# Moving SyncE's stores and loads in the max and Chebyshev stages of a four-block graph kernel

## Chip, cores and metric

The kernel runs on one core of a Trainium2 chip. The metric is device time in microseconds. Engines: PE is TensorE, DVE is VectorE, ACT is ScalarE, POOL is GpSimd and SP is SyncE, which here only waits for semaphores and issues DMAs.

## The reference

50,000 nodes with 96 channels, 25,000 edges sorted by destination. Four graph blocks follow each other, each added to its input and normalised over the channels:

```python
edge_index = jnp.stack([src, dst])
x = _layernorm(x + _L0_gnn_ref(x, ...))          # GIN: sum over edges, two layers
x = _layernorm(x + _L1_gnn_ref(x, edge_index))   # 16 hops of a normalised sum
x = _layernorm(x + _L2_gnn_ref(x, ...))          # twice: max over edges, then leaky relu
x = _layernorm(x + _L3_gnn_ref(x, ...))          # Chebyshev filters of 2, 3, 4 terms, softmax mix, batch norm
```

The change lies in the third and fourth block. Their cores are

```python
def _egnn_conv(x, src, dst, edge_attr, W_msg, W_edge, W_root, b):
    msg = x[src] @ W_msg + edge_attr @ W_edge
    agg = jax.ops.segment_max(msg, dst, num_segments=x.shape[0])
    agg = jnp.where(jnp.isneginf(agg), 0.0, agg)
    return agg + x @ W_root + b
...
def prop(h):
    return jax.ops.segment_sum(wn[:, None] * h[row], col, num_segments=n)
...
Tx1 = prop(Tx0)
out = out + Tx1 @ w[1]
for k in range(2, K):
    Tx2 = 2.0 * prop(Tx1) - Tx0
    out = out + Tx2 @ w[k]
    Tx0, Tx1 = (Tx1, Tx2)
```

## The kernel before

Edges are cut into GROUPS = 49 groups of 512, nodes into 98 tiles of 512. A pass over the edges goes group by group: GpSimd gathers 4 x 128 rows of a table in DRAM (gather_group, line 796, with a ring of 7 buffers G), TensorE turns them so that channels lie on partitions (turn, or turn_add with weights), VectorE scans along the edges (a running sum, or a running maximum, that restarts at each new destination), TensorE turns the result back (back), and VectorE writes the group's new rows. SyncE stores them into the table that the next pass gathers from, so each pass starts only once the last store of the one before has landed.

The passes are SUM0, HOP1 to HOP16, MAX1, MAX2, CHEB1, CHEB2, CHEB3, and then a final pass over nodes and groups. Nothing reorders work: each engine executes a list written out by hand, as loops over a step number s in which a helper for group s, s-1, s-2 and so on is called. Waits are on semaphores that count finished groups; a wait in an engine's list holds up everything behind it on that engine. A semaphore is shared in turn by several stages (m_leaky goes on with the count of ycd, m_copied with xcop_n, m_xd with kept).

The edit touches four loops of SyncE.

**MAX1.** TensorE adds the edge term (add_edges, 1166) to the gathered rows (turn_add, 1172), VectorE takes the running maximum and m_out (2085) adds the root term r_ld, applies the leaky relu and signals m_leaky. ScalarE copies the turned rows (m_copy, 1495), TensorE multiplies (m_mix, 1184), and ScalarE's parts (1479) puts messages and root terms into m_rm, two buffers. SyncE: e_load (607) loads edge attributes, r_load (601) root terms, m_store (612) stores two tables.

**MAX2.** m_out (lines 2092, 2103, 2104) also adds the state. ScalarE's m_sums (1511) and m_squares (1522) and VectorE's m_mean (2106) and m_x3 (2111) normalise; m_scaled (1530) makes the scaled rows, m_copy the turned rows in mT, two buffers. x3_store (632) and xT_store (636) store them. ScalarE's and VectorE's order in a step:

```python
for s in range(GROUPS + 5):          # ScalarE
    m_copy(1, s - 4); m_scaled(s - 3); m_squares(s - 2); m_sums(s - 1)
for s in range(GROUPS + 3):          # VectorE
    scan(MAX2, s); m_mean(s - 2); m_out(1, s - 1); m_x3(s - 3)
```

(the bounds on the group number are left out). m_copy of group g waits until xT_store(g-2) has landed. r_load for the count m waits for m_leaky to reach m-2.

**CHEB2.** TensorE turns group s+1, computes features(s-2) (1212: x_l, u1_l and the fresh us against folded weights) and turns group s back. VectorE writes q_rows (2156) and u_rows (2137). SyncE stores them (q_store 659, u_store 654), loads node factors (nd_load 669), stores the features that ScalarE's f_keep (1549) copied (f_store 701), and loads x and u1 for the features (x_loads 686: lines 696 and 697), three buffers each; x_loads of group g waits until the features of group g-3 are done.

**CHEB3.** TensorE's features4 (1227) and h_turn (1241), VectorE's h_top, h_weigh and h_join, ScalarE's h_raise, h_scaled and h_sums (1571). SyncE: nd_load, x_loads, f_load (705), h_store (724).

Of the kernel before, what the change touches and what calls it, by code (L numbers as in the profile page):

```python
# [17 lines left out]
GROUPS = -(-E // GRP)  # L18
# [65 lines left out]
def v3(ap, w=C):  # L84
    return ap.rearrange("p (q c) -> p q c", c=w)
# [10 lines left out]
def slot_rows(tab, base, g):  # L96

    return tab[base + g * GRP:base + (g + 1) * GRP, :].rearrange("(p q) c -> p q c", p=P)
# [19 lines left out]
def build(nc, t):  # L118
    ctx = ExitStack()
    with ctx:  # L120
# [191 lines left out]
        def at(name, v):  # L312

            return base.get(name, 0) + v
# [46 lines left out]
        def landed(eng, sems, n, each=16):  # L361

            for j, s in enumerate(sems):
                eng.wait_ge(S[s], at(s, each * len(range(j, n, len(sems)))))
# [16 lines left out]
        for chain in ((("sqd", BOTH), ("l_sq", GROUPS), ("m_sq", GROUPS), ("z_sq", BOTH)),  # L381
                      (("xturned", BOTH), ("l_t", GROUPS), ("m_t", 2 * GROUPS), ("h_t", GROUPS)),
                      (("xcop_n", TILES), ("l_c", GROUPS), ("m_copied", 2 * GROUPS), ("h_T", GROUPS)),
                      (("xcop_s", GROUPS), ("l_x2", GROUPS), ("m_x3", GROUPS), ("h_made", GROUPS)),
                      (("zed", GROUPS), ("l_m", GROUPS), ("m_mm", GROUPS), ("f_mixed", GROUPS), ("z_mixed", BOTH)),
                      (("w1d", BOTH), ("l_e", GROUPS), ("m_ev", GROUPS), ("f_out", GROUPS), ("z_relu", BOTH)),
                      (("ycd", BOTH), ("m_leaky", 2 * GROUPS), ("h_mixed", GROUPS)),
                      (("relud", BOTH), ("m_sum", GROUPS), ("h_top", GROUPS)),
                      (("gout", BOTH), ("m_mean", GROUPS), ("h_w", GROUPS), ("z_out", BOTH)),
                      (("kept", 16), ("m_xd", GROUPS), ("h_t2", GROUPS)),  # L390
                      (("acop", len(CHUNKS)), ("h_exp", GROUPS)),
                      (("hot", Q * GROUPS), ("bins_hot", Q * GROUPS), ("q_made", 2 * Q * GROUPS)),
                      (("histed", Q * GROUPS), ("bins_in", Q * GROUPS), ("u_made", 3 * GROUPS)),
                      (("map_dve", 3), ("dis_dve", 2), ("bn_dve", 2)),
                      (("map_pe", 2), ("bn_act", 1))):
            for (old, left), (name, _) in zip(chain, chain[1:]):
                goes_on(name, old, left)
# [22 lines left out]
        def _(sp):  # L420
# [180 lines left out]
            def r_load(n, g):  # L601
                m = n * GROUPS + g
                if m - 2 > 0:
                    sp.wait_ge(S["m_leaky"], at("m_leaky", m - 2))
                D(v3(r_ld[m % 3]), slot_rows(r_tab, 0, g)).then_inc(S[rld[m % 3]], 16)

            def e_load(n, g):
                m = n * GROUPS + g
                sp.wait_ge(S["taken"], quarters(turn_no(MAX1, 0) + m - 3))
                D(e_ld[m % 3][0:32, :], t["edge_t"][:, g * GRP:(g + 1) * GRP]).then_inc(S[eld[m % 3]], 16)  # L610

            def m_store(g):
                sp.wait_ge(S["m_ev"], at("m_ev", g + 1))
                x = GROUPS + g
                rm = v3(m_rm[x % 2], 2 * C)
                D(slot_rows(m_tab[1], NP, g), rm[:, :, C:2 * C]).then_inc(S[rm_st[x % 2]], 16)
                D(slot_rows(r_tab, 0, g), rm[:, :, 0:C]).then_inc(S[rm_st[x % 2]], 16)
# [3 lines left out]
            for g in range(3):  # L621
                e_load(0, g)
                r_load(0, g)
            for s in range(GROUPS + 4):
                if s + 3 < GROUPS:
                    e_load(0, s + 3)
                    r_load(0, s + 3)
                if s >= 4:
                    m_store(s - 4)
            landed(sp, rm_st, 2 * GROUPS, 32)  # L630

            def x3_store(g):
                sp.wait_ge(S["m_xd"], at("m_xd", g + 1))
                D(slot_rows(xd_tab, NP, g), v3(m_c[g % 2])).then_inc(S[xd_st[g % 2]], 16)

            def xT_store(g):
                sp.wait_ge(S["m_copied"], at("m_copied", GROUPS + g + 1))
                D(xT_d[:, g * GRP:(g + 1) * GRP], mT[g % 2][0:C, :]).then_inc(S[xT_st[g % 2]], 16)

            for g in range(3):  # L640
                e_load(1, g)
                r_load(1, g)
            for s in range(GROUPS + 5):
                if s + 3 < GROUPS:
                    e_load(1, s + 3)
                    r_load(1, s + 3)
                if 4 <= s < GROUPS + 4:
                    x3_store(s - 4)
                if s >= 5:
                    xT_store(s - 5)  # L650
            landed(sp, xT_st, GROUPS)


            def u_store(n, g):
                m = n * GROUPS + g
                sp.wait_ge(S["u_made"], at("u_made", m + 1))
                D(uT_d[n][:, g * GRP:(g + 1) * GRP], us[m % 4][0:C, :]).then_inc(S[u_st[m % 4]], 16)

            def q_store(n, g):
                m = n * GROUPS + g  # L660
                if g < LAST:
                    sp.wait_ge(S["q_made"], at("q_made", quarters(m)))
                    D(slot_rows(q_tab[n], 0, g), v3(q_st[m % 3])).then_inc(S[qst[m % 3]], 16)
                    return
                for q in range(Q):
                    sp.wait_ge(S["q_made"], at("q_made", quarters(m, q)))
                    D(slot_part(q_tab[n], 0, g, q), q_st[m % 3][:, q * C:(q + 1) * C]).then_inc(S[qst[m % 3]], 16)

            def nd_load(i):

                if i < 3:
                    sp.wait_ge(S["scanned"], quarters(turn_no(MAX2, LAST)))
                if i - 2 > 0:
                    sp.wait_ge(S["u_made"], at("u_made", i - 2))
                g = i % GROUPS
                D(nd_l[i % 3][0:C, :], diss_d[g * GRP:(g + 1) * GRP].partition_broadcast(C)).then_inc(S[nld[i % 3]], 16)
# [9 lines left out]
            def x_loads(n, g):  # L686

                m = n * GROUPS + g
                if n == 0:
                    if g - 2 > 0:  # L690
                        sp.wait_ge(S["f_mixed"], at("f_mixed", g - 2))
                else:
                    sp.wait_ge(S["f_mixed"], at("f_mixed", GROUPS))
                    if g - 2 > 0:
                        sp.wait_ge(S["h_mixed"], at("h_mixed", g - 2))
                D(x_l[m % 3][0:C, :], xT_d[:, g * GRP:(g + 1) * GRP]).then_inc(S[fld[m % 3]], 16)
                D(u1_l[m % 3][0:C, :], uT_d[0][:, g * GRP:(g + 1) * GRP]).then_inc(S[fld[m % 3]], 16)
                if n == 1:
                    D(u2_l[m % 3][0:C, :], uT_d[1][:, g * GRP:(g + 1) * GRP]).then_inc(S[fld[m % 3]], 16)

            def f_store(g):
                sp.wait_ge(S["f_out"], at("f_out", g + 1))
                D(slot_rows(f23_d, 0, g), v3(f_l[g % 3], 2 * C)).then_inc(S[f_st[g % 3]], 16)

            def f_load(g):
                if g - 2 > 0:
                    sp.wait_ge(S["h_made"], at("h_made", g - 2))
                D(v3(f_l[g % 3], 2 * C), slot_rows(f23_d, 0, g)).then_inc(S[frd[g % 3]], 16)

            for g in range(3):  # L710
                x_loads(0, g)
            for s in range(GROUPS + 3):
                if s < GROUPS:
                    q_store(1, s)
                    nd_load(GROUPS + s + 3)
                    u_store(1, s)
                if s >= 3:
                    f_store(s - 3)
                    if s < GROUPS:
                        x_loads(0, s)  # L720
            landed(sp, f_st, GROUPS)
            landed(sp, u_st, 2 * GROUPS)

            def h_store(g):
                sp.wait_ge(S["h_T"], at("h_T", g + 1))
                D(hTs_d[:, g * GRP:(g + 1) * GRP], hT_s[g % 2][0:C, :]).then_inc(S[hT_st[g % 2]], 16)

            for g in range(3):
                x_loads(1, g)
                f_load(g)  # L730
            for s in range(GROUPS + 7):
                if s + 3 < GROUPS:
                    nd_load(2 * GROUPS + s + 3)
                if 3 <= s < GROUPS:
                    x_loads(1, s)
                if 6 <= s < GROUPS + 3:
                    f_load(s - 3)
                if s >= 7:
                    h_store(s - 7)


            sp.wait_ge(S["os_x3"], 16 * TILES)
# [1562 lines left out]
```

## Time and profile before

| | us |
|---|---|
| three runs | 7732.61, 7752.73, 7759.28 (median 7752.73) |
| the profiled execution | 7730.04 |
| its span | 7728.3 |
| PE busy | 4929.2 (64%) |
| POOL busy | 4673.5 (60%) |
| DVE busy | 4249.6 (55%) |
| ACT busy | 3058.1 (40%) |
| longest share of the chain that ended last | POOL gathers (L789), 40% |
| mean granted TensorE clock | 0.643 of 2.4 GHz |

Busy times overlap, so they don't add up to the span. The chain is the sequence of waits that ended last, followed back from the last instruction. The granted clock is 1.00 at 2.4 GHz and 0.50 at 1.2 GHz; a value between is a mean over the stretch. SyncE's instructions are DMA issues and are not counted as busy.

### The profile page before, as it was taken

How to read it: one execution, taken by the hardware profiler on the slowest of the kernel's cores; microseconds unless marked ns; L12 is line 12 of the kernel's file. 1: busy time of each engine (PE TensorE's matmuls, PEld its weight loads, DVE VectorE, ACT ScalarE, POOL GpSimd, SP SyncE). 2: the span in 40 equal slices, each digit the busy share in tenths (PEclk: the TensorE clock that was granted, in tenths of full speed). 3: DMA queues.
4: the chain of work that ended last, by engine and by line, in shares of the span. 5: the costliest groups of instructions: out<-in, count | busy, mean ns of one | idle time of the engine just before them, and what ended most of it. 6: DMA issues, size and time to landing. Idle time of an engine off the chain costs nothing.

```text
span 7728.3 us, 88317 instructions
## 1 busy us (share of the span) xinstructions
PE 4929.2 (64%) x24060; PEld 4030.6 (52%) x24060; DVE 4249.6 (55%) x8612; ACT 3058.1 (40%) x10993; POOL 4673.5 (60%) x4718
## 2 busy tenths in 40 slices
PE   4899886666666666666666633478654257887552
PEld 2687634555555555555555522366433247886452
DVE  4544487676667666666766644454433443375331
ACT  1443323454445444545544422452344001134562
POOL 7243377777777777777777777767531675461027
PEclk7876696666656666666666655578755557676555
DMA  3742245555555555555555544455422456675441
GB/s 102 217 123 78 69 121 131 143 153 144 144 143 154 141 144 144 152 143 143 153 143 141 140 114 110 118 143 149 117 80 74 135 160 193 185 221 159 158 134 52
DMA packets 862680, 1056.15 MB, mean 137 GB/s; under 512 B 334282, under 2 KB 691926, under 8 KB 862097
## 3 DMA queue, kind: packets, MB, share of 16 engines
q1 hardware_dynamic: 711666, 821.68, 33.1%
q0 software_dynamic: 150528, 228.82, 15.4%
q8 instruction: 204, 3.34, 0.2%
q14 instruction: 282, 2.31, 0.1%
HBM read 598.71 MB, written 454.11 MB: 136 GB/s over the span
## 4 chain that ended last, share of the span: by engine, by line
POOL 42%; issue 17%; PE 9%; DMA 8%; DVE 4%; ACT 4%; SPq 1%; DVEq 0%; POOLq 0%; ACTq 0%
POOL G L789 40%; PE ps L1238 3%; POOL out L852 2%; DMA x<-x_tab 2%; DMA xT_d<-W 2%; PE ps L1275 1%; DMA x<-u1T_d 1%; DMA r_tab<-W 1%; ACT spare L1526 1%; ACT W L1535 1%; ACT spare L1519 1%; PE ps L1012 1%; PE ps L999 1%; ACT x L1596 1%; DMA G<-hop_tab,dst_i 1%
## 5 line engine op out<-in xcount | busy, mean ns | idle before, releaser
L971 PE MATMUL ps<-ident,G 128*96 128x128 f32 x3724 | 886.8, 381 | 1773.7 <-DMA G<-hop_tab,dst_i 803.7
L789 POOL DMA_INDIRECT G<-hop_tab,hop_i x1568 | 1559.8, 995 | 631.5 <-issue 475.0
L789 POOL DMA_INDIRECT G<-hop_tab,dst_i x1568 | 1554.9, 992 | 569.4 <-issue 490.0
L971 PEld LDWEIGHTS ps<-ident,G 128*96 128x96 f32 x3724 | 546.6, 171 | 1970.0 <-DMA G<-hop_tab,dst_i 890.7
L1793 DVE TENSOR_TENSOR_SCAN sc<-keep,sc,ps 96x512 f32<-96x512 uint8 (+1 forms) x985 | 1194.9, 1213 | 639.9 <-issue 413.9
L1342 ACT ACTIVATE x<-x,w_hop 128x96 f32<-128x96 f32 x2940 | 860.4, 362 | 1302.1 <-DVE x L1812 1300.4
L980 PE MATMUL ps<-ident,sc 96*128 96x96 f32 x3920 | 729.0, 327 | 98.6 <-DVE sc L1793 86.9
L980 PEld LDWEIGHTS ps<-ident,sc 96*128 96x128 f32 x3920 | 631.4, 202 | 169.4 <-issue 136.4
L999 PE MATMUL ps<-ident,x 128*96 128x128 f32 x1960 | 451.2, 389 | 243.5 <-ACT W L1502 217.6
L789 POOL DMA_INDIRECT G<-q_tab,src_i x392 | 407.0, 1038 | 314.3 <-PE ps L971 134.8
L789 POOL DMA_INDIRECT G<-m_tab,hop_i x392 | 373.0, 952 | 353.0 <-PE ps L1176 179.1
L1006 PE MATMUL ps<-wrm,x 97*128 97x96 f32 x3136 | 543.9, 348 | 1.8 <-ACT x L1349 1.7
L1006 PEld LDWEIGHTS ps<-wrm,x 97*128 97x128 f32 x3136 | 532.8, 264 | 3.9 <-ACT x L1349 2.9
L999 PEld LDWEIGHTS ps<-ident,x 128*96 128x96 f32 x1960 | 354.6, 187 | 320.7 <-issue 262.2
L1812 DVE TENSOR_TENSOR x<-ps,x 128x384 f32<-128x384 f32 (+1 forms) x832 | 426.0, 512 | 170.4 <-issue 108.0
L852 POOL DMA_INDIRECT out<-x x196 | 196.6, 1003 | 533.5 <-DMA out<-x 474.7
L1275 PE MATMUL ps<-pmat,x 96*128 96x96 f32 x1176 | 296.6, 434 | 274.6 <-ACT x L1596 273.1
L1826 DVE TENSOR_SCALAR x<-ps 128x384 f32<-128x384 f32 x196 | 109.2, 557 | 607.1 <-PE ps L1006 607.1
L789 POOL DMA_INDIRECT G<-aug,src_i x196 | 185.1, 944 | 417.3 <-PE ps L888 212.1
L1275 PEld LDWEIGHTS ps<-pmat,x 96*128 96x128 f32 x1176 | 261.6, 328 | 309.7 <-ACT x L1596 301.5
L1802 DVE TENSOR_TENSOR x<-x 128x384 f32<-128x384 f32 x735 | 401.2, 546 | 26.6 <-DMA x<-b_tab 26.3
L1050 PE MATMUL ps<-x 97*128 97x291 f32 x784 | 374.6, 624 | 7.9 <-DVE x L1827 7.9
(284 smaller groups left out, 9930.7 us busy)
## 6 DMA issues: line engine op xcount, KB each, us to landing
hop_tab<-x SPq DMA_DIRECT2D x867, 192.0 KB, 2.6
x<-b_tab SPq DMA_DIRECT2D x784, 192.0 KB, 3.3
m_tab<-x SPq DMA_DIRECT2D x196, 192.0 KB
x<-in_x SPq DMA_DIRECT2D x148, 192.0 KB, 3.9
x<-diss_d SPq DMA_DIRECT2D x147, 192.0 KB, 3.3
G<-hop_tab,hop_i POOLq DMA_INDIRECT x1568, 2.9
G<-hop_tab,dst_i POOLq DMA_INDIRECT x1568, 3.2
aug<-x SPq DMA_DIRECT2D x98, 196.0 KB, 3.2
```

Source lines behind the costliest of these rows:

```text
L789: pl.indirect_dma_start(out, None, table, bass.IndirectOffsetOnAxis(ap=idx[:, col:col + 1], axis=0)).then_inc(S[s], 16)
L852: pl.indirect_dma_start(t["out"], bass.IndirectOffsetOnAxis(ap=put_i[:, col:col + 1], axis=0), z_s[g % R][:, q * C:(q + 1) * C], None, bou ...
L971: ins = TP(pin_of(m, qs)[0:C, blk(q)], G[:, g % R, q * C:(q + 1) * C], ident[:, :])
L980: ins = TP(pout_of(m, qs)[:, q * C:(q + 1) * C], sc[m % 3][0:C, blk(q)], ident[0:C, 0:C])
L999: ins = TP(out[0:C, blk(q)], src[:, q * C:(q + 1) * C], ident[:, :])
L1006: ins = MM(OB[1 + b][:, q * C:(q + 1) * C], lhs[0:C + 1, blk(q)], w[:, b * C:(b + 1) * C], start=True, stop=True, skip_group_check=True)
L1050: ins = MM(OB[1 + q % 2][:, 0:FW], oT3[0:C + 1, blk(q)], w_feat[0], start=True, stop=True)
L1275: ins = MM(bank[m % 4][:, q * C:(q + 1) * C], z_r[m % 3][0:C, blk(q)], pmat[:, :], start=True, stop=True, skip_group_check=True)
L1342: ins = A(state_q(g, q), pre[(m - GROUPS) % 3][:, q * C:(q + 1) * C], ACT.Copy, scale=w_hop[:, col:col + 1])
L1793: V.tensor_tensor_scan(sc[m % 3][0:C, lo:hi], (keep if mask is None else mask)[0:C, at_], pin_of(m, qs)[0:C, lo:hi], start, *ops).then_inc ...
L1802: TT(pre[m % 3], state(g), b_ld[m % 5], ALU.add).then_inc(S["pred"], 1)
L1812: TT(row[:, at_], pout_of(m, qs)[:, at_], row[:, at_], ALU.add).then_inc(S["lifted"], len(qs))
```

## The change

In MAX1 and MAX2 the stores of a step (m_store; x3_store and xT_store) are issued one step sooner and ahead of r_load, and r_load is called for the same group one step later, for group s+2 instead of s+3, as the last of its step. In CHEB2 x_loads is called two steps sooner and ahead of f_store, and f_store one step sooner. In CHEB3 x_loads, f_load and h_store are each called one step sooner. The loops are one step shorter. No helper is changed.

```diff
@@ -621,12 +621,13 @@
             for g in range(3):
                 e_load(0, g)
                 r_load(0, g)
-            for s in range(GROUPS + 4):
+            for s in range(GROUPS + 3):
                 if s + 3 < GROUPS:
                     e_load(0, s + 3)
-                    r_load(0, s + 3)
-                if s >= 4:
-                    m_store(s - 4)
+                if s >= 3:
+                    m_store(s - 3)
+                if 3 <= s + 2 < GROUPS:
+                    r_load(0, s + 2)
             landed(sp, rm_st, 2 * GROUPS, 32)
@@ -640,14 +641,15 @@
-            for s in range(GROUPS + 5):
+            for s in range(GROUPS + 4):
                 if s + 3 < GROUPS:
                     e_load(1, s + 3)
-                    r_load(1, s + 3)
-                if 4 <= s < GROUPS + 4:
-                    x3_store(s - 4)
-                if s >= 5:
-                    xT_store(s - 5)
+                if 3 <= s < GROUPS + 3:
+                    x3_store(s - 3)
+                if s >= 4:
+                    xT_store(s - 4)
+                if 3 <= s + 2 < GROUPS:
+                    r_load(1, s + 2)
             landed(sp, xT_st, GROUPS)
@@ -709,15 +711,15 @@
-            for s in range(GROUPS + 3):
+            for s in range(GROUPS + 2):
                 if s < GROUPS:
                     q_store(1, s)
                     nd_load(GROUPS + s + 3)
                     u_store(1, s)
-                if s >= 3:
-                    f_store(s - 3)
-                    if s < GROUPS:
-                        x_loads(0, s)
+                if 3 <= s + 2 < GROUPS:
+                    x_loads(0, s + 2)
+                if s >= 2:
+                    f_store(s - 2)
@@ -728,15 +730,15 @@
-            for s in range(GROUPS + 7):
+            for s in range(GROUPS + 6):
                 if s + 3 < GROUPS:
                     nd_load(2 * GROUPS + s + 3)
-                if 3 <= s < GROUPS:
-                    x_loads(1, s)
-                if 6 <= s < GROUPS + 3:
-                    f_load(s - 3)
-                if s >= 7:
-                    h_store(s - 7)
+                if 3 <= s + 1 < GROUPS:
+                    x_loads(1, s + 1)
+                if 3 <= s - 2 < GROUPS:
+                    f_load(s - 2)
+                if s >= 6:
+                    h_store(s - 6)
```

How SyncE's list reads at the start of MAX2's stores. L634 is x3_store (L635 in the change), L638 xT_store (L639), L605 r_load, L610 e_load; the names in brackets are the semaphores waited for (kept is m_xd, xcop_n is m_copied, ycd is m_leaky). Before:

```order
L634 DMA xd_tab<-W 128x384 [waits kept]
L610 DMA x<-in_edge_t 32x512 [waits taken]
L605 DMA x<-r_tab 128x384 [waits ycd]
L634 DMA xd_tab<-W 128x384 [waits kept]
L638 DMA xT_d<-W 96x512 [waits xcop_n]
L610 DMA x<-in_edge_t 32x512 [waits taken]
```

With the change:

```order
L635 DMA xd_tab<-W 128x384 [waits kept]
L605 DMA x<-r_tab 128x384 [waits ycd]
L610 DMA x<-in_edge_t 32x512 [waits taken]
L635 DMA xd_tab<-W 128x384 [waits kept]
L639 DMA xT_d<-W 96x512 [waits xcop_n]
L605 DMA x<-r_tab 128x384 [waits ycd]
```

The wait for ycd (m_leaky) of a step now stands behind the step's stores instead of ahead of them.

SyncE's list at the first x_loads inside CHEB2's loop. L663 is q_store (L665), L676 nd_load (L678), L657 u_store (L659), L703 f_store (L705), L696 and L697 x_loads (L698 and L699); zed is f_mixed, w1d is f_out. Before, from the fourth q_store on:

```order
L663 DMA q_tab<-x 128x384 [waits hot]
L676 DMA x<-diss_d 96x512 [waits histed]
L657 DMA u2T_d<-x 96x512 [waits histed]
L703 DMA f_d<-x 128x768 [waits w1d]
L696 DMA x<-xT_d 96x512 [waits zed]
L697 DMA x<-u1T_d 96x512
```

With the change, from the second q_store on:

```order
L665 DMA q_tab<-x 128x384 [waits hot]
L678 DMA x<-diss_d 96x512 [waits histed]
L659 DMA u2T_d<-x 96x512 [waits histed]
L698 DMA x<-xT_d 96x512 [waits zed]
L699 DMA x<-u1T_d 96x512
L665 DMA q_tab<-x 128x384 [waits hot]
L678 DMA x<-diss_d 96x512 [waits histed]
L659 DMA u2T_d<-x 96x512 [waits histed]
L698 DMA x<-xT_d 96x512 [waits zed]
L699 DMA x<-u1T_d 96x512
L705 DMA f_d<-x 128x768 [waits w1d]
```

The loads of a group stand two q_stores sooner, and ahead of f_store.

## Rows read from the trace of the kernel before

**Rows 1.** Windows: stretch, us, busy PE PEld DVE ACT POOL, PEclk, DMA, GB/s

```profile
5207.00:5490.00 283.00, 235.70 (x1276) 176.13 (x1276) 117.55 (x147) 66.00 (x147) 188.88 (x199) 0.89 0.58 150
5490.00:6012.00 522.00, 267.98 (x881) 166.88 (x880) 205.62 (x493) 217.91 (x1078) 184.68 (x195) 0.51 0.28 80
6283.00:6700.00 417.00, 325.25 (x1558) 316.38 (x1559) 138.78 (x153) 41.31 (x96) 215.62 (x212) 0.68 0.60 187
6700.00:7095.00 395.00, 332.84 (x1972) 314.75 (x1970) 266.48 (x598) 126.47 (x446) 191.43 (x181) 0.69 0.69 194
```

**Rows 2.** Chain that ended last, one step of MAX2 (start us, us, what)

```profile
5766.65 0.34 SPq L605
...
5767.51 3.51 DMA xT_d<-W
...
5771.57 1.17 ACT W L1535 x4
...
5776.96 0.57 DVE W L2104
```

**Rows 3.** Timeline of SP in MAX2: x3_store (start us, us, engine, line, what)

```profile
5528.94 0.43 SPq L634 DMA_DIRECT2D xd_tab<-W  x1
...
5971.62 0.43 SPq L634 DMA_DIRECT2D xd_tab<-W  x1
...
5984.92 0.32 SPq L634 DMA_DIRECT2D xd_tab<-W  x1
...
5992.07 0.32 SPq L634 DMA_DIRECT2D xd_tab<-W  x1
```

**Rows 4.** Timeline of PE and DVE in MAX2 ([idle before <-releaser])

```profile
5760.92 1.06 PE L999 MATMUL ps<-ident,x 128*96 128x128 f32 x4 [5.17 <-ACT W L1502]
...
5766.74 1.05 DVE L2116 TENSOR_SCALAR x<-W,small 128x96 f32<-128x96 f32 x4
...
5767.71 1.27 DVE L1793 TENSOR_TENSOR_SCAN sc<-x,sc,ps 96x512 f32<-96x512 bf16 x1
```

**Rows 5.** Waits of ACT in MAX1 (us in total, times, longest us)

```profile
ACT W L1483 <- DMA r_tab<-W: 142.1, 34, 6.2
```

**Rows 6.** Timeline of DVE and POOL: MAX1's last scan, MAX2's first gather

```profile
5469.11 1.28 DVE L1793 TENSOR_TENSOR_SCAN sc<-x,sc,ps 96x512 f32<-96x512 bf16 x1 [0.92 <-PE ps L1176]
...
5487.33 0.94 POOL L789 DMA_INDIRECT G<-m_tab,hop_i  x1 [33.72 <-DMA r_tab<-W]
```

**Rows 7.** Waits of PE in CHEB2

```profile
PE ps L1222 <- DMA x<-u1T_d: 66.5, 21, 4.4
```

**Rows 8.** Timeline of DVE in CHEB2: q_rows of groups 2 and 47

```profile
6314.24 0.56 DVE L2163 TENSOR_TENSOR x<-ps,x 128x384 f32<-128x384 f32 x1 [6.14 <-PE ps L980]
...
6665.84 0.56 DVE L2163 TENSOR_TENSOR x<-ps,x 128x384 f32<-128x384 f32 x1 [1.79 <-issue]
```

**Rows 9.** Timeline of PE in CHEB2: first matmuls of a quarter of features

```profile
6444.65 1.01 PE L1222 MATMUL ps<-x 97*128 97x192 f32 x2 [3.50 <-DMA x<-u1T_d]
...
6453.08 0.85 PE L1222 MATMUL ps<-x 97*128 97x192 f32 x2
...
6454.32 0.52 PE L1222 MATMUL ps<-x 97*128 97x192 f32 x2
...
6455.19 0.52 PE L1222 MATMUL ps<-x 97*128 97x192 f32 x2
```

**Rows 10.** Window of one us in CHEB2, PE alone: busy, PEclk, DMA, GB/s

```profile
6443.00:6444.00 1.00, 0.00 (x0) 0.82 0.94 321
```

**Rows 11.** Window of the fastest 25 us of CHEB3 (columns as in rows 1)

```profile
6900.00:6925.00 25.00, 18.91 (x163) 17.99 (x163) 23.09 (x55) 10.37 (x39) 18.23 (x17) 1.00 0.91 265
```

**Rows 12.** Timeline of PE in CHEB3: features4

```profile
6757.50 3.79 PE L1238 MATMUL ps<-x 97*128 97x99 f32 x32 [1.19 <-DVE W L2181]
...
6763.35 3.79 PE L1238 MATMUL ps<-x 97*128 97x99 f32 x32 [1.19 <-DVE W L2181]
...
6786.45 7.12 PE L1238 MATMUL ps<-x 97*128 97x99 f32 x32 [0.77 <-DVE W L2181]
```

## The prediction

> **What bounds the kernel now.** I read the stage windows first [rows 1]. Four stretches run the edited loops: MAX1 (5207 to 5490 us), MAX2 (5490 to 6012), CHEB2 (6283 to 6700) and CHEB3 (6700 to 7095), 49 groups in each. What stands out is MAX2: 522 us in which no engine is busy for more than 268 us. A stage in which every engine is half idle is bound by a chain that goes round once a step, so I read the chain of waits there.
>
> One step of that chain [rows 2] goes: at 5766.65 SyncE, which was waiting for the last VectorE operation of m_out (line 2104, m_leaky), issues r_load; then x3_store; then xT_store at 5767.51, which lands 3.51 us later; then ScalarE's m_copy, which waited for the landing because mT has two buffers; then m_scaled from 5771.57, m_squares, m_sums; then VectorE's m_mean and m_out, whose last operation ends at 5777.53. Period: 10.9 us. The store that lands is that of group s-5 or so; its data had long been ready. It is late only since it stands in SyncE's queue behind the r_load of the same step, which waits for the newest sum. The first and the forty-second x3_store are 442.7 us apart [rows 3]: 41 steps of 10.80 us. After that the queue holds no r_load any more, and the stores are 7.15 us apart [rows 3]. So the trace of before already shows the step without this wait.
>
> MAX1 has the same shape: ScalarE waits 34 times, 142.1 us, for the landing of a store [rows 5]. But there GpSimd's gathers set a pace too. The last was issued by 5453.61 (5487.33 less the idle 33.72 before it), so 49 groups took 246.6 us from the window's start at 5207, 5.03 us each, and the stage runs only some 30 us longer [rows 6]. In CHEB2 TensorE waits for x_loads' second transfer (u1) 21 times, 66.5 us [rows 7], and its clock falls in such waits [rows 10]. In CHEB3 TensorE is the bound (332.8 us busy of 395), waiting only 1.19 or 0.77 us a step for VectorE's h_weigh [rows 12].
>
> **The change part by part.** No transfer and no wait is added or removed. The order on SyncE alone moves; the other engines and GpSimd's queue execute what they did. So each term is a wait that goes, less what is late next.
>
> *MAX2.* x3_store and xT_store move one step up and ahead of r_load. In step s SyncE now waits for m_xd(s-3) and m_copied(s-4), which ScalarE makes in its own step s; xT_store lands some 4 us later, and the copy that needs it stands two ScalarE steps on. That leaves the round: m_x3 on VectorE (from 5766.65 to the end of its last operation at 5767.79, 1.14 us [rows 2, 4]), then m_scaled to the end of m_out (5771.57 to 5777.53, 5.96 us [rows 2]); sum 7.10 us, and the 7.15 us between the late stores agree. The scan, 1.27 us [rows 4], fits on VectorE while ScalarE works. TensorE needs 268.0/49 = 5.5 us a step at a granted clock of 0.51 [rows 1], the gathers 5.03 [rows 6]: both below 7.15. r_load itself moves to a later place, behind the stores: it now waits for m_leaky one group earlier, about 3.5 us of ScalarE and SyncE work pass before its turn, and m_out wants it three steps (21 us) later, so I price it at nothing; if that cover were gone it would be one landing of 3.5 us a step. Gain: 41 x (10.80 - 7.15) = 150 us, and one more landing of 3.5 us that the last r_load held up: 153. Bounds 140 and 157.
>
> *MAX1.* m_store moves up in the same way and the wait goes, but the gathers remain at 5.03 us a group against (283 / 49) 5.8 now. The end of the stage counts: the last scan begins at 5469.11 [rows 6], 15.5 us after the last gather was issued. A gather's landing of the size of a store's, 3.5 us [rows 2], and some 2 us for the matmuls put it at 5459.5 at the earliest. So at most 9.6 us; at the low end nothing, if TensorE's slower stretches make the delay by themselves. I take 8, near the upper end, since TensorE's 4.8 us a step are under 5.03.
>
> *CHEB2.* x_loads moves up two steps and ahead of f_store. It now waits on SyncE for the features of group s-1, and what it loads is wanted for group s+2: a landing of the size of [rows 2], 3.5 us, has the features of two groups as cover. f_store follows it and is wanted three groups later: nothing. The 21 waits go, but they are worth more or less than 66.5 us because of the clock. Now a step is (6665.84 - 6314.24) / 45 = 7.81 us [rows 8]. At half clock a step of TensorE is 8.43 us (6444.65 to 6453.08), at full clock a quarter of the features is 0.87 us, which makes 3.5 us and with the two sets of transposes about 4.4 [rows 9]. In one microsecond of such a wait TensorE is idle all the time and the mean clock is 0.82 [rows 10]: there it goes from 2.4 to 1.2 GHz, and the features after it run at half speed. Without the wait the full clock should hold longer. Then not TensorE but traffic bounds a step: 187 GB/s [rows 1] x 7.81 us is 1.46 MB, at the 265 GB/s of the fastest stretch [rows 11] 5.5 us (gathers: 5.03). For the mean clock I take 0.84, nearer to MAX1's 0.89 than to CHEB3's 0.69 [rows 1], as the gathers would pace it as in MAX1. That is 68% of the time at 5.5 us a step and 32% at 8.43: 6.2 us. Gain 45 x (7.81 - 6.18) = 73 us. Bounds: all at full clock 104; all at half clock a loss of 27 us.
>
> *CHEB3.* x_loads, f_load and h_store move up one step each. TensorE's chain waits for h_weigh, and h_weigh for TensorE's turn; none of the three is in it. Zero. What hides it is TensorE's own 3.79 or 7.12 us of matmuls a step [rows 12]; the beat of the clock may shift by a stretch, some 20 us either way.
>
> **Sum:** 8 + 153 + 73 = 234 us. The profiled execution took 7730.0 us (span 7728.3), so 7496. The three runs shown were 7732.6, 7752.7 and 7759.3; the median is 22.7 above the profiled one. I add half of that, 11 us, to each case: 7507.
>
> **The rivals.**
> *The clock stays low in CHEB2.* Once TensorE no longer stops, each step still has two sets of transposes beside a gap in which the gathers are waited for, as CHEB3 has transposes beside its 1.19 us, and CHEB3's clock is only 0.69 though it hardly waits [rows 1, 12]. With 0.69 in CHEB2: 38% at 5.5 and 62% at 8.43 us, 7.0 us a step, gain 36 instead of 73: 7544; with half clock throughout 7607. For it: CHEB3. Against it: MAX1's 0.89 at the gathers' pace. The Trainium skill (TensorE: Matmul & The Clock Gate, "Part 4: PE-mode transpose") holds that transposes do not count as work for the clock gate the way matmuls do; by that rule this rival is the likelier one, and no row here separates the transposes from the gap beside them.
>
> *Another wait takes the store's place in MAX2.* TensorE's turn of x3 (1.06 us [rows 4]) and ScalarE's copy behind it (0.55, from the landing at 5771.02 to m_scaled at 5771.57 [rows 2]) are done a step ahead now; if both fell into the round a step were 8.8 us, and 41 x 2.0 = 82 us would be gained instead of 153: 7578. Against it: the steps of 7.15 us have the same copies.
>
> *Slower: the clock is lost in three stages.* The mechanism: with steps paced by gathers, each of TensorE's steps ends in a short gap beside its transposes where every second one ended in a long wait, and if such gaps are enough it keeps to 1.2 GHz. MAX1's work is 4.81 us a step at 0.89, at 0.50 it is 8.6: 49 x 8.6 - 283 = +137 us. CHEB2 +27. CHEB3's 332.8 us busy at 0.69 would be 459 at 0.50, +64 over its 395. Together +228 against -153: 75 us slower, 7816. It decides once these losses pass 153 us, for which MAX1 and CHEB2 together just do. Against it: the clock falls here in waits, and the change takes waits away.
>
> *Nothing changes:* the stores are moved but the landing is not what ScalarE waits for: 7741. Against it: the chain and the step of 7.15 us.
>
> **How the numbers follow.** Forecast 0.60, low clock in CHEB2 0.25, another wait in MAX2 0.07, nothing 0.04, slower 0.04. The predicted time is that of the first, 7507. The low end takes all upper bounds (10 + 157 + 104 and 20 of CHEB3's beat, without the 11 us): 7440. The high end takes in half clock throughout CHEB2: 7610; the second rival's 7578 is inside. Faster by over 0.3% (about what a measurement of this kernel can tell from none, 23 us): 0.92; within it 0.04; slower 0.04.
>
> **What would show it.** MAX2 some 370 us long, its x3_stores 7.15 us apart from the fifth on, m_copy no longer behind DMA xT_d, and the chain going m_x3, m_scaled, m_squares, m_sums, m_mean, m_out. MAX1 ending 8 us sooner after its last gather, with no waits for r_tab. CHEB2 without waits of L1222 for u1T_d, about 340 us, with a clock above 0.8. CHEB3 as it was. I am wrong if MAX2's steps are over 8 us or if CHEB2 is no shorter.

## The result and the profile after

The changed kernel takes 7459.3 us (median of 4 runs, 7429.7 to 7467.9) against 7756.0 us (median of 4 runs, 7732.6 to 7779.3): ratio 0.9622, 95% interval [0.9592, 0.9652], 3.8% faster. Its profiled execution has a span of 7466.2 us against 7728.3, 262.1 us less. The medians are 296.7 us apart. Of the 34.5 us between the two figures, 26.0 are that the profiled execution of before (7730.0 us) was quicker than its median and 8.6 that the profiled one of after (7467.9) was slower than its own.

Where it went is read from GpSimd's timeline: a stage runs from the first gather of its pass to the first gather of the next one (CHEB3 here includes the final pass, to the end of the span).

| us | before | after | difference | forecast |
|---|---|---|---|---|
| up to MAX1 | 5207.3 | 5210.8 | +3.5 | 0 |
| MAX1 | 280.0 | 268.2 | -11.8 | -8 |
| MAX2 | 524.1 | 373.1 | -151.0 | -153 |
| CHEB1 | 272.3 | 272.2 | -0.1 | 0 |
| CHEB2 | 397.4 | 289.3 | -108.1 | -73 |
| CHEB3 and final pass | 1047.1 | 1052.6 | +5.5 | 0 |

The windows of the four stages after (columns as in rows 1; the last one is CHEB3 without its start and end):

```profile
5210.00:5479.00 269.00, 220.77 (x1274) 167.16 (x1274) 117.04 (x147) 65.81 (x147) 187.14 (x196) 0.93 0.59 156
5479.00:5852.00 373.00, 281.06 (x882) 161.38 (x882) 205.87 (x493) 217.45 (x1078) 190.40 (x196) 0.51 0.40 113
6124.00:6413.00 289.00, 244.77 (x1520) 233.66 (x1520) 140.03 (x153) 40.11 (x94) 198.56 (x196) 0.85 0.83 264
6439.00:6817.00 378.00, 329.74 (x1931) 314.03 (x1930) 250.73 (x560) 115.66 (x411) 188.27 (x177) 0.68 0.70 195
```

Against [rows 1]: VectorE and ScalarE are busy in MAX2 for the same 206 and 217 us as before, in 373 us instead of 522. In CHEB2 the mean clock is 0.85 instead of 0.68.

**MAX2.** One step of the chain of waits after the change (start us, us, what), which answers to [rows 2]:

```profile
5642.72 1.01 DVE x L2118 x3
5643.75 1.17 ACT W L1537 x4
5644.92 1.44 ACT spare L1528 x8
...
5646.86 0.90 ACT spare L1521 x6
...
5647.95 0.57 DVE x L2094
...
5648.55 0.57 DVE W L2105
...
5649.14 0.56 DVE W L2106
```

No DMA is in it any more. It goes m_x3 (L2118), m_scaled (L1537), m_squares (L1528), m_sums (L1521), m_out (from L2094), the order that was forecast. The x3_stores in SyncE's timeline:

```profile
5652.10 0.32 SPq L635 DMA_DIRECT2D xd_tab<-W  x1
5652.47 0.43 SPq L639 DMA_DIRECT2D xT_d<-W  x1
5652.94 0.45 SPq L605 DMA_DIRECT2D x<-r_tab  x1
5653.43 0.43 SPq L610 DMA_DIRECT2D x<-in_edge_t  x1
5659.45 0.32 SPq L635 DMA_DIRECT2D xd_tab<-W  x1
...
5811.25 0.32 SPq L635 DMA_DIRECT2D xd_tab<-W  x1
...
5818.40 0.32 SPq L635 DMA_DIRECT2D xd_tab<-W  x1
```

The store now stands ahead of r_load, and the stores are 7.15 us apart (some 7.35), where [rows 3] had 10.80. The first 41 steps take 295.9 us, 7.22 each, instead of 442.7.

**MAX1.** ScalarE's waits (us in total, times, longest), and the end of the stage, as [rows 5, 6]:

```profile
ACT W L1485 <- PE ps L1014: 170.8, 47, 6.6
```

```profile
5460.82 1.28 DVE L1795 TENSOR_TENSOR_SCAN sc<-x,sc,ps 96x512 f32<-96x512 bf16 x1 [2.34 <-PE ps L1178]
...
5479.03 0.95 POOL L791 DMA_INDIRECT G<-m_tab,hop_i  x1 [21.62 <-DMA r_tab<-W]
```

ScalarE still waits, but its releaser has changed: it waits for TensorE, no longer for a landing (the end of a transfer). What came of it is at the end of the stage: from the last gather's issue to the next pass 21.6 us instead of 33.7.

**CHEB2.** TensorE's waits in 6140 to 6400, as [rows 7]:

```profile
PE ps L973 <- DMA G<-q_tab,src_i: 20.9, 13, 3.7
PE ps L1224 <- ACT x L1555: 7.0, 26, 0.3
PE ps L982 <- DVE sc L1795: 4.1, 4, 2.0
```

The wait for u1 is gone. q_rows of groups 2 and 47, as [rows 8]: 236.5 us for 45 steps, 5.26 each instead of 7.81.

```profile
6154.86 0.56 DVE L2165 TENSOR_TENSOR x<-ps,x 128x384 f32<-128x384 f32 x1 [6.14 <-PE ps L982]
...
6391.40 0.56 DVE L2165 TENSOR_TENSOR x<-ps,x 128x384 f32<-128x384 f32 x1 [1.61 <-issue]
```

### The profile page after: what moved, and what is told of

Same layout as the page of the kernel before. It is cut to its first block, busy times and chain, and to the rows that moved or that the text cites. A ratio compares the mean times of both kernels' runs of the same rounds, so it can differ in the third digit from the quotient of the medians.

```text
span 7466.2 us, 88317 instructions
## 1 busy us (share of the span) xinstructions
PE 4887.3 (65%) x24060; PEld 3968.6 (53%) x24060; DVE 4250.2 (57%) x8612; ACT 3058.0 (41%) x10993; POOL 4686.0 (63%) x4718
## 4 chain that ended last, share of the span: by engine, by line
POOL 48%; issue 17%; PE 7%; DMA 4%; DVE 4%; ACT 4%; SPq 1%; POOLq 0%; DVEq 0%; ACTq 0%
POOL G L791 46%; PE ps L1240 3%; POOL out L854 3%; DMA x<-x_tab 2%; PE ps L1277 1%; ACT spare L1528 1%; ACT W L1537 1%; ACT spare L1521 1%; DMA G<-hop_tab,dst_i 1%; DVE x L2118 1%; ACT x L1598 1%; PE ps L1001 1%; PE ps L1008 0%; PE ps L973 0%; DMA G<-hop_tab,hop_i 0%
```

## The experiments

### Each part by itself

Four kernels, each the kernel before with one of the diff's four hunks (one per stage).

**The hunk of MAX2 alone.**

> The edit of MAX2 alone, on the kernel before. Theory (the landing of xT_store leaves the round, the rest of the round is the new step): MAX2 from its first gather to CHEB1's first gather takes 373 us instead of 524, x3_stores 7.15 us apart, the whole kernel 151 us less (ratio 0.980 to 0.981), and no other stage moves by over 15 us. Rival (part of MAX2's gain came from the other stages' edits, for instance from a clock left high): less than 140 us.

7583.2 us, ratio 0.977 [0.9736, 0.9803]. MAX2 takes 372.7 us, CHEB2 398.4 and CHEB3 with the final pass 1051.1. The theory holds in the stage; the ratio is a little below what was expected, by about what the interval leaves open. MAX1 took 291.2 us in this execution, 11 more than in the profile of before, which is the spread described under MAX1 below.

**The hunk of CHEB2 alone.**

> The edit of CHEB2 alone, on the kernel before. Theory (the waits for u1 go, the clock stays high, the step falls to 4.8 us): CHEB2 takes about 289 us instead of 397, mean clock 0.84, the kernel about 108 us less (ratio 0.986), the waits for u1 are gone. Rival (the wait alone counts, the clock would have come up anyway): the gain is about the 66.5 us of the 21 waits, ratio 0.991.

7619.1 us, ratio 0.9808 [0.9772, 0.9844]. CHEB2 takes 287.7 us, mean clock 0.87. The rival's 66.5 us are too few: the stage is 109.7 us shorter. With the clock higher, TensorE is busy for 239 us in it instead of 308, for about the same matmuls (1524 records and 1500). The ratio of the whole kernel is lower than the 0.986 expected, which lies outside the interval; the stage in the profile is as expected, and where the other 16 us between the medians' 126 and the stage's 110 lie was not found.

**The hunk of MAX1 alone.**

> The edit of MAX1 alone, on the kernel before. Theory (the gathers set the pace, only the end of the stage comes sooner): 8 to 12 us less, ratio 0.9985, ScalarE's waits for r_tab gone. Rival (it was the 142 us of waits that counted): 50 us or more less.

7715.8 us, ratio 0.9954 [0.9929, 0.9979], so 16 to 55 us less, more than the 8 to 12 expected, less than the rival's 50 except at the very end. The stage takes 267.2 us. Here the profiles of all the kernels help: with MAX1 as before it took 280.0, 291.2, 295.8, 280.4, 292.3, 290.2, 282.8 and 286.2 us, mean 287.4; with the hunk 268.2, 267.2, 266.3, 267.9, 268.2 and 267.2, mean 267.5. So the edit is worth 20 us on average over these profiles, and it takes the spread away. The spread lies at the end of the stage: from the last gather's issue to the next pass it was 31.7 to 49.3 us with the old order and 21.6 to 22.5 with the new one. The trace of before was one in which the old order did well.

**The hunk of CHEB3 alone.**

> The edit of CHEB3 alone, on the kernel before. Theory (none of the moved transfers is in TensorE's round): within 15 us of the kernel before, ratio 0.998 to 1.002, although ScalarE's 56 us of waits for hTs_d go. Rival (they were in it): some 20 to 56 us less.

7740.4 us, ratio 0.9989 [0.9968, 1.001]: no difference that can be told. CHEB3 with the final pass takes 1047.7 us. ScalarE's 56.2 us of waits for hTs_d are gone, as expected, and nothing came of it. The theory holds.

Each hunk moves its own stage, and no other beyond what it varies by without being edited: the stretch up to MAX1 lay between 5193 and 5230 us in the profiles here, CHEB3 with the final pass between 1042 and 1061. Added up, the four medians give 322 us, the whole change 297; the four stages give 151, 110, 20 (MAX1 on average) and none, 281.

### Which half of MAX2's edit does it

Stores ahead of the load, in their old step:

```diff
                 if s + 3 < GROUPS:
                     e_load(1, s + 3)
-                    r_load(1, s + 3)
                 if 4 <= s < GROUPS + 4:
                     x3_store(s - 4)
                 if s >= 5:
                     xT_store(s - 5)
+                if s + 3 < GROUPS:
+                    r_load(1, s + 3)
```

> On the kernel before, MAX2 alone: the stores keep their group numbers (s-4, s-5) and are only put ahead of r_load(s+3). A store of xT then follows the r_load of the step before; by the chain it lands about 4.8 us after that sum and is wanted 6.3 us after it. Theory (the place in the queue alone suffices): MAX2's steps are 7.15 us, the stage 373 to 380 us, 150 us less. Rival (the step sooner is needed): steps of 8.5 us or more, the stage over 430 us.

MAX2: 372.5 us; ratio 0.9801 [0.9755, 0.9846]. Its SyncE timeline shows how: the stores now follow the r_load of the step before at once, xT_store (L638) 1.3 us after it, and that is in time: ScalarE has no wait for its landing in this trace.

```profile
5702.56 0.33 SPq L605 DMA_DIRECT2D x<-r_tab  x1
5702.93 0.43 SPq L610 DMA_DIRECT2D x<-in_edge_t  x1
5703.40 0.42 SPq L634 DMA_DIRECT2D xd_tab<-W  x1
5703.87 0.43 SPq L638 DMA_DIRECT2D xT_d<-W  x1
5709.91 0.33 SPq L605 DMA_DIRECT2D x<-r_tab  x1
```

Stores one step sooner, the load of group s+2 left ahead of them:

```diff
                 if s + 3 < GROUPS:
                     e_load(1, s + 3)
+                if 3 <= s + 2 < GROUPS:
+                    r_load(1, s + 2)
                 if 3 <= s < GROUPS + 3:
                     x3_store(s - 3)
                 if s >= 4:
                     xT_store(s - 4)
-                if 3 <= s + 2 < GROUPS:
-                    r_load(1, s + 2)
```

> On the kernel before, MAX2 alone: stores one step sooner (s-3, s-4), r_load for group s+2, but r_load left AHEAD of the stores. It waits for the sum before the one it waited for. Theory (m_leaky of that group comes before m_xd on the chain, so the order within a step is worth nothing once the step is sooner): steps of 7.15 us, the stage 373 us, as with the whole edit. Rival (being ahead of the load matters): over 400 us.

MAX2: 372.5 us; ratio 0.9801 [0.9754, 0.9848]. Either half is enough. What counts is how many groups lie between the sum that SyncE waits for and the store behind it. Before, xT_store stood behind the wait for the sum of the group five later; here it is four, then three, and with the whole hunk two, and all three give 372 to 373 us. One group less was worth the whole wait, the second and the third nothing.

### How much lead CHEB2's loads need

x_loads in its old step, only ahead of f_store:

```diff
-                if s >= 3:
-                    f_store(s - 3)
-                    if s < GROUPS:
-                        x_loads(0, s)
+                if 3 <= s < GROUPS:
+                    x_loads(0, s)
+                if s >= 3:
+                    f_store(s - 3)
```

> On the kernel before, CHEB2 alone: x_loads(0, s) stays in its step and is only put ahead of f_store(s-3). It saves one issue, 0.4 to 0.5 us, of a wait of 3.5 us. Theory: the waits for u1 stay, at about 3 us each, and CHEB2 stays within 10 us of 397. Rival (the 384 KB of f_store delay the load's landing): the waits get under 2 us and the stage is 20 us or more shorter.

7716.0 us, ratio 0.9963 [0.9919, 1.0007], by itself no difference that can be told. In the profile the stage takes 365.2 us, 32 less; where CHEB2 was not edited it took 395.9 to 402.6. TensorE's waits in 6300 to 6600 of it:

```profile
PE ps L1222 <- DMA x<-u1T_d: 43.3, 21, 4.0
```

Neither theory as stated: the waits are 2.1 us each, not 3, and the stage gains 32 us, not under 10. Moving past one 384 KB store took 1.1 us off a wait, more than the 0.46 us of its issue. The mean clock of the stage is 0.73, against 0.68 before. One u1 load behind f_store, in the kernel before, and one ahead of it:

```profile
6439.89 0.93 SPq L697 DMA_DIRECT2D x<-u1T_d  x1
```

```profile
6439.43 0.44 SPq L697 DMA_DIRECT2D x<-u1T_d  x1
```

The issue itself took 0.97 us on average behind the store and 0.47 ahead of it. From the start of the issue to the landing the median is 4.9 us before and 4.8 here, so little is left for the store's traffic to have delayed; and SyncE did not wait for f_store's data, which was ready in both. By this some 0.5 us of the 1.1 are the place in the queue and up to 0.5 the shorter issue; neither was changed by itself, and why the issue is long behind the store is not shown.

x_loads one step sooner instead of two, f_store in its old step:

```diff
-                if 3 <= s + 2 < GROUPS:
-                    x_loads(0, s + 2)
-                if s >= 2:
-                    f_store(s - 2)
+                if 3 <= s + 1 < GROUPS:
+                    x_loads(0, s + 1)
+                if s >= 3:
+                    f_store(s - 3)
```

> On the kernel before, CHEB2 alone: x_loads(0, s+1), one step sooner instead of two, and ahead of f_store(s-3), which keeps its step. One step is 4.8 us or more, a wait was 3.5 us. Theory (any cover of over 3.5 us ends the waits, and the clock then stays up): CHEB2 about 290 us, clock 0.84, as with two steps. Rival (at the faster pace transfers land later and the second step is needed): over 320 us with waits for u1 left.

7633.5 us, ratio 0.9837 [0.9793, 0.9881]; the stage 292.0 us, mean clock 0.86, and no wait for u1. One step is enough; between this and the whole hunk alone lie 4 us of the stage.

### The gap and the clock in CHEB3

The forecast's first rival said that transposes beside a gap lower the clock. Two kernels, both on the changed one, take the gap away in different ways. The first turns TensorE's order round, with no work added:

```diff
+                if 0 <= s - 6 < GROUPS:
+                    h_turn(s - 6)
                 if 0 <= s - 2 < GROUPS:
                     features4(s - 2)
-                if 0 <= s - 6 < GROUPS:
-                    h_turn(s - 6)
```

> The changed kernel, with TensorE's order in CHEB3 turned round: h_turn(s-6) ahead of features4(s-2). VectorE's h_weigh waits for h_turn, and the next features4 for h_weigh; that round of 5.87 us at full clock holds the idle 1.19 us. Theory (in CHEB3 the gap beside the transposes costs the idle time and the clock): the wait of L1240 for h_weigh goes, CHEB3's steps fall to about 5.5 us, VectorE's busy time, the mean clock in CHEB3 rises from 0.67 to over 0.8, 50 to 100 us less. Rival (the clock of CHEB3 is low because of its short matmuls, gap or none): the clock stays under 0.75 and less than 40 us are gained.

7361.0 us, ratio to the kernel before 0.9492 [0.9451, 0.9532], 98 us under the changed kernel's median; CHEB3 with the final pass 954.6 instead of 1052.6 us. TensorE's waits for h_weigh fall from 45.3 us (44 times) to 6.3 (11 times). Others take a part of their place: h_turn now waits for ScalarE, and ScalarE for the landing of h_store (waits in 6429 to 6717):

```profile
PE ps L1001 <- ACT x L1578: 24.0, 22, 2.5
ACT W L1577 <- DMA hTs_d<-W: 108.4, 40, 4.7
```

The second puts added work into the gap:

```diff
                 if 0 <= s - 2 < GROUPS:
+                    for _ in range(4):
+                        MM(bank[2][:, 0:P], ident[:, :], ident[:, :], start=True, stop=True, skip_group_check=True)
                     features4(s - 2)
```

> The changed kernel, with four extra 128 x 128 matmuls of the identity into an unused bank ahead of each features4 in CHEB3, results thrown away. They lie in the idle gap of 1.19 us (0.85 us at full clock, 1.7 at half). Theory (the gap lowers the clock): the clock in CHEB3 rises over 0.8 and the stage gets shorter in spite of the added work. Rival (the clock follows something else): the clock as before, and some 0.9 us more per step at half clock, 20 to 40 us more.

7377.3 us, ratio 0.9525 [0.9481, 0.9568]; CHEB3 with the final pass 958.9 us. Windows of CHEB3 (columns as in rows 1), first h_turn_first, then fill:

```profile
6429.00:6717.00 288.00, 252.33 (x1938) 241.34 (x1937) 252.59 (x578) 118.92 (x429) 190.21 (x178) 0.89 0.96 258
```

```profile
6444.00:6736.00 292.00, 273.54 (x2325) 265.52 (x2323) 254.22 (x572) 118.55 (x423) 195.11 (x176) 0.98 0.86 252
```

Two steps of TensorE's timeline with fill:

```profile
6601.23 0.60 PE L1001 MATMUL ps<-ident,W 128*96 128x128 f32 x4
6601.67 0.60 PE L973 MATMUL ps<-ident,G 128*96 128x128 f32 x4
6602.11 1.06 PE L1268 MATMUL ps<-ident 128*128 128x128 f32 x8
6603.46 3.79 PE L1240 MATMUL ps<-x 97*128 97x99 f32 x32 [0.29 <-DVE W L2185]
...
6607.96 1.06 PE L1268 MATMUL ps<-ident 128*128 128x128 f32 x8
6609.37 3.79 PE L1240 MATMUL ps<-x 97*128 97x99 f32 x32 [0.36 <-DVE W L2185]
```

With the same round of 5.9 us as at full clock before [rows 12] and 196 matmuls more (a trace records each as two), the stage is 94 us shorter, since the clock stays at 0.98 where it was 0.68. That the added matmuls are work, and not only a filled gap, could be a reason of its own; but h_turn_first adds none (1938 records against 1931), and its clock is 0.89. So in CHEB3 it is the gap that costs the clock, beside transposes that stay as they were. The changed kernel was timed in another session than these two; by the ratios to the kernel before, timed beside each (0.9622, 0.9492, 0.9525), they gain 101 and 75 us on it, by the medians 98 and 82.

The Trainium skill (TensorE: Matmul & The Clock Gate, "Part 4: PE-mode transpose") says that transposes do not count for the clock gate as matmuls do. No run here tests it: both runs fill the gap and leave the transposes. CHEB2 after the change has two sets of transposes in every step too, at a mean clock of 0.85.

### MAX2's new round, and both together

```diff
+                if 0 <= s - 3 < GROUPS:
+                    m_x3(s - 3)
                 if 0 <= s - 2 < GROUPS:
                     m_mean(s - 2)
                 if 0 <= s - 1 < GROUPS:
                     m_out(1, s - 1)
-                if 0 <= s - 3 < GROUPS:
-                    m_x3(s - 3)
```

> The changed kernel, with VectorE's order in MAX2 turned round: m_x3(s-3) ahead of m_mean(s-2) and m_out(s-1). The round of 7.15 us is m_x3, m_scaled, m_squares, m_sums, m_mean, m_out. Theory (this round is the bound now): m_x3 and m_scaled then lie beside m_out, and the step falls to what TensorE needs at half clock or the gathers, 5.1 to 5.9 us, 55 to 95 us less. Rival (TensorE or the stores are as late already): steps over 6.5 us, less than 30 us.

7376.1 us, ratio 0.952 [0.9486, 0.9554]; MAX2 takes 278.5 us instead of 373.1. The chain of waits in the middle of the stage has nothing but gathers:

```profile
5639.15 0.94 POOL G L791
5640.09 0.30 issue
5640.40 0.95 POOL G L791
5641.34 0.30 issue
```

So the round of 7.15 us (the waits that follow each other once a step) was the bound, and behind it the gathers' 5.0 us. The mean clock rose from 0.51 to 0.69, which was not expected.

> The changed kernel with both new orders, x3_early in MAX2 and h_turn_first in CHEB3, which lie in different stages. Theory (stages add up): about 98 us less for the one and 83 us less for the other than the change's 7459, so 7270 to 7300, ratio to the kernel before 0.938 to 0.943. Rival (the clock or the DMA engines tie the stages together): over 7330.

7283.3 us, ratio 0.9385 [0.9359, 0.9411], faster than both kernels of this study: 176 us under the changed one. MAX2 275.7 us, CHEB3 with the final pass 967.8. The stages add up again, within 13 us: CHEB3 with the final pass was 954.6 us with h_turn_first alone, at a mean clock of 0.89, and here that clock is 0.82 (6345 to 6640).

## Why the prediction was right, step by step

**The bound.** Right. Reading the half-idle stage as a round of waits gave the right stage and the right transfer, and the trace of before held the answer in its last steps: 7.15 us between stores [rows 3], 7.15 us after.

**MAX2**, 153 us forecast, 151.0 measured. Every member of the new round was named; r_load's later place cost nothing, as priced. The 41 steps gave 147 us where 150 were forecast, since some steps are 7.35 us long. The rival that TensorE's turn and ScalarE's copy fall into the round (steps of 8.8 us) did not come up.

**MAX1**, 8 us forecast with an upper bound of 9.6: mis-sized, and the bound was wrong. In the profiled pair it is 11.8 us. I had put the last scan 5.9 us after the last gather's issue (the two terms named, landing 3.5 and matmuls 2, make 5.5); it came 3.4 us after it (5457.4 to 5460.8). And I read one execution as if the stage had one length. Over the kernels run here it varied by 16 us with the old order and by 2 with the new one, so the term is 20 us on average. The clock of the stage did not fall to 0.50, as the slower rival had it; it is 0.93.

**CHEB2**, 73 us forecast, 108.1 measured for the stage and 115 for the 45 steps that the forecast priced: mis-sized. The clock was sized right: 0.84 taken, 0.85 measured. What failed is the sentence that traffic bounds a step at 265 GB/s to 5.5 us. At full clock a step takes 4.8 us, and one window of 25 us of such a stretch (columns as in rows 1) reads:

```profile
6219.00:6244.00 25.00, 21.89 (x155) 20.72 (x154) 14.26 (x15) 3.89 (x10) 19.20 (x20) 1.00 0.98 327
```

327 GB/s. The 265 of [rows 11] was not a ceiling: CHEB3 moves about as much per step as CHEB2, and its round of 5.87 us asks for no more. I took a stage's demand for the chip's limit. Without that round, in h_turn_first, CHEB3 itself moves more:

```profile
6544.00:6569.00 25.00, 22.06 (x189) 20.49 (x188) 23.82 (x53) 11.39 (x41) 19.51 (x19) 1.00 1.05 296
```

The 1.46 MB was wrong too: it multiplies the mean rate of a window that includes the stage's slow ends by the length of a steady step. After the change 264 GB/s over 289 us make 1.56 MB a step. At 265 GB/s that would be 5.9 us, so the two errors partly cancelled. In steps of 4.8 us it is 327 GB/s, with the DMA engines busy all the time (0.98) and TensorE for 21.9 of 25 us; which of the two would end such a step first was not tested.

The Trainium skill (DMA: Bandwidth & Descriptors, "Where 436 GB/s comes from") puts the limit between HBM and SBUF at about 358 GB/s per core; the 327 seen here lies under it, and no run here shows the limit itself. By that figure 1.56 MB would be an estimated 4.4 us a step.

With 4.8 us the forecast's formula gives 0.70/4.8 + 0.30/8.43 steps per us, 5.5 us a step; 5.26 was measured, and GpSimd's issue of 5.0 is next. The upper bound of 104 us for this term was too low for the same reason.

**CHEB3**, zero forecast, no difference measured (0.9989 [0.9968, 1.001]).

**The sum.** 234 us forecast, 262.1 in the profiled pair: of the 28 missing, 35 came from CHEB2 and 4 from MAX1; against them stand 2 in MAX2 and 9 in stretches that the change does not touch or does not move. The medians' 296.7 is higher by MAX1's average (8 us) and by where the profiled executions lie in their spread. The time of 7459.3 lies in the stated range, 48 us under the forecast and 19 above the low end. That it lies inside is in part luck: CHEB2 passed its upper bound by 4 us and MAX1 its own by 2, and the low end held since it also counted 20 us of CHEB3's beat, which did not come; without them it would have been about 7460, where the measured time is. Of the rivals, the low clock did not come up in CHEB2, though its mechanism is real in CHEB3. The rival supposed a gap for the gathers in every step; the trace after has one of over 0.5 us in only 9 steps of the 45 between 6155 and 6392, the longest 2.8 us, and else waits of at most 0.3 us. That this kept the clock up fits CHEB3's runs; it was not tested in CHEB2.

## What to carry to other kernels

A store that stands in one queue behind a load which waits for the newest result is late by that result, and whoever needs its buffer is late with it. Count the groups between the wait and the store; one group less can be the whole gain, and here more was worth nothing. Before pricing such a change, look at the first and last steps of the loop, where the wait is absent: they show the step that will remain. Take the bytes of a step from its transfers or from a whole stage, not from a mean rate times the length of a steady step. A rate seen in one stage is no ceiling for another: here even stretches with full DMA engines moved 296 GB/s in one and 327 in the other. And where TensorE waits a microsecond each step beside transposes, look at its clock: closing that gap made the stage 94 to 98 us shorter here, even with work whose result is thrown away.

## What of the hardware was not expected

- The granted clock of a stage follows short gaps: 0.68 with a gap of about 1.2 us in a step of 5.87, 0.98 with the gap cut to 0.3 us by added matmuls, 0.89 where it was cut by reordering. The gap stood beside transposes in all of them.
- The 16 DMA engines moved 327 GB/s at a share of 0.98 in CHEB2's mix of gathers, loads and stores, and in CHEB3's no more than 296 at a share that the profile gives as 1.05 (25 us windows; h_turn_first).
- With a 384 KB store ahead of a load instead of behind it, TensorE's 21 waits for the load were 1.1 us longer each, although the store's issue takes 0.46 us; the load's own issue took 0.97 us instead of 0.47.
